# One run of attention scores over four PSUM banks, with neighbouring TensorE work regrouped

## What was changed

Scores of a block are made in one run into four banks (`pS0`, `pS1`, `pA0`, `pA1`), released together at its end; block 0 keeps the old form (`first_scores`). The run stands before the third group of the last layer, whose groups then come in two pairs around it. The scorer's output moves from `pA1` to `pB0`, with the waits that this needs. The first two weighings of the values stand together behind the third hidden chunk. Ahead of the second block, attention output and pooling come before the pair products of the second half of the expert matrices, four filler matmuls go, and ScalarE copies in another order; in that step it also copies the values before the exponentials.

```diff
--- before.py
+++ after.py
@@ -171,7 +171,7 @@
         pooled = ctx.enter_context(nc.psum_tensor("pooled", [P, Q4, 512], F32))
         pA0, pA1, pS0, pS1 = (pooled[:, q, :] for q in range(Q4))
         pV, pB0, pB1, pB2 = (bank(n) for n in ("pV", "pB0", "pB1", "pB2"))
-        pS = [pS0, pS1]
+        pS, SC = [pS0, pS1], [pS0, pS1, pA0, pA1]
         GIN = [pB1, pB2, pS0, pS1]
         WOUT = [[pB1, pA0, pB0, pB2], [pB1, pS0, pB0, pB2]]
 
@@ -524,7 +524,7 @@
                 act.activation(aT[:, :], pA1[:, :], ACT.Copy).then_inc(aT_sb, 1)
 
             def expert_out(half, j):
-                act.wait_ge(weff_ps, Q4 * half + j + 1)
+                act.wait_ge(weff_ps, 2 * Q4 if half == 1 else j + 1)
                 act.activation(weff[:, 2 * j:2 * j + 2, 2 * half:2 * half + 2, :].rearrange("p k c d -> p c k d"),
                                WOUT[half][j][:, :].rearrange("p (c k d) -> p c k d", c=2, k=2),
                                ACT.Copy).then_inc(weff_sb, 1)
@@ -585,11 +585,11 @@
             spread_weights(1)
             act.wait_ge(prep, P_PRODUCTS)
             weight_highs(N_I, W_I, F)
+            x2_high(0)
+            expert_out(1, 2)
             expert_out(1, 0)
             expert_out(1, 1)
-            expert_out(1, 2)
             expert_out(1, 3)
-            x2_high(0)
 
             def step_of(n, last, next_block=True):
                 queries(n)
@@ -598,10 +598,13 @@
                     tanh(n + 1)
                 if last is not None:
                     token_major(last)
+                if last is None:
+                    values(n)
                 if next_block:
                     l0_exps(n + 1)
                 exps(n, 0)
-                values(n)
+                if last is not None:
+                    values(n)
                 exps(n, 1)
                 relu(n - 1, 0)
                 relu(n - 1, 1)
@@ -648,11 +651,13 @@
                     last = mm(pV[S * q:S * q + S, 0:P], w1_s[:, 0:A0], rows[:, :, q, :], start=True, stop=True)
                 last.then_inc(h_ps, 1)
 
-            def scorer_out(i):
+            def scorer_out(i, ps=pB0):
 
                 at(pe, th_sb, i + 1)
-                at(pe, q_sb, i)
-                mm(pA1[:, 0:P], vblk[:, :], th[:, :], start=True, stop=True).then_inc(s_ps, 1)
+                if ps is pB0:
+                    at(pe, low_sb, 2 * (i - 2) + 1)
+                    at(pe, x3n_sb, i - 2)
+                mm(ps[:, 0:P], vblk[:, :], th[:, :], start=True, stop=True).then_inc(s_ps, 1)
 
             def first_pooling():
 
@@ -669,6 +674,7 @@
                 at(pe, ld_xN, 16 * (i + 1))
                 at(pe, spread_sb, Q4 * i)
                 at(pe, k_sb, i)
+                at(pe, sc_sb, G * i)
                 for g in range(G):
                     last = mm(pA0[:, P * g:P * g + P], xN[:, g, :], poolP[:, g, :], start=True, stop=True)
                 last.then_inc(pool_ps, 1)
@@ -694,12 +700,29 @@
             def by_head(ps):
                 return ps[:, :].rearrange("p (h g t) -> p h g t", h=H4, g=G)
 
-            def scores(i, pair):
+            def scores(i):
+
+                at(pe, q_sb, i + 1)
+                at(pe, k_sb, i + 1)
+                at(pe, g_sb, FC * (i - 1))
+                at(pe, sc_sb, HG * i)
+                pe.sem_inc(sc_begun, 1)
+                last = [None] * HG
+                for g in range(G):
+                    for q in range(Q4):
+                        row = slice(P * g + S * q, P * g + S * q + S)
+                        for hg in range(HG):
+                            k = slice(S * hg, S * hg + S)
+                            last[hg] = mm(by_head(SC[hg])[S * q:S * q + S, :, g, :], qT[k, row], kb[k, :, row],
+                                          start=True, stop=True)
+                for hg in range(HG):
+                    last[hg].then_inc(sc_ps, 1)
+
+            def first_scores(i, pair):
 
                 if pair == 0:
                     at(pe, q_sb, i + 1)
                     at(pe, k_sb, i + 1)
-                    at(pe, g_sb, FC * (i - 1))
                 at(pe, sc_sb, HG * i + 2 * pair)
                 pe.sem_inc(sc_begun, 1)
                 last = [None, None]
@@ -762,6 +785,8 @@
                 if c == 2:
 
                     at(pe, x3n_sb, i - 1 if isinstance(i, int) and i == NBLK - 1 else i)
+                    if not (isinstance(i, int) and i >= NBLK - 2):
+                        at(pe, l0_step, L0_STEPS * (i + 2) + 1)
                 if c == 3:
                     at(pe, hid_sb, FC * i + 1)
                 parts3(HID[c][:, :], weight(N_I, c), whole(x2p), True, False)
@@ -912,7 +937,7 @@
             scorer_in(0)
             keep_busy(2, pS0, x2p[0])
             pe.wait_ge(vblk_sb, 1 + Q4)
-            scorer_out(0)
+            scorer_out(0, pA1)
             keep_busy(12, pS0, x2p[0])
             first_pooling()
             keep_busy(2, pV, x2p[0])
@@ -924,12 +949,12 @@
             pe.wait_ge(ld_cols, 16)
             prepare_wo()
             keep_busy(3, pS0, x2p[0])
-            scores(0, 0)
+            first_scores(0, 0)
             keep_busy(3, pA0, x2p[0])
             prepare_wi()
             prepare_last_bias()
             keep_busy(4, pA0, x2p[0])
-            scores(0, 1)
+            first_scores(0, 1)
             keep_busy(3, pA0, x2p[0])
             base_out(0, 0)
             out_factor()
@@ -939,7 +964,7 @@
             pe.wait_ge(th_sb, 2)
             weigh(0, 0)
             pe.wait_ge(aT_sb, 1)
-            scorer_out(1)
+            scorer_out(1, pA1)
             base_out(0, 2)
             base_out(0, 3)
             pairs_out(0)
@@ -950,13 +975,10 @@
             weigh(0, 3)
             base_out(1, 2)
             base_out(1, 3)
+            attn_out(0)
+            pe.wait_ge(weff_sb, 2)
+            pooling(1)
             pairs_out(1)
-            pe.wait_ge(w_high, 2)
-            attn_out(0)
-            pe.wait_ge(weff_sb, 5)
-            pooling(1)
-            pe.wait_ge(weff_sb, 6)
-            keep_busy(4, pS0, ffn_p[0])
 
             def step_of(n, last, next_block=True):
 
@@ -965,9 +987,11 @@
                 queries(n)
                 keys(n)
                 if last is None:
-                    pe.wait_ge(weff_sb, 2 * Q4)
+                    pe.wait_ge(weff_sb, Q4 + 1)
+                    pe.wait_ge(w_high, 2)
                     pe.wait_ge(w_low, 1)
                     low(n - 1)
+                    pe.wait_ge(weff_sb, 2 * Q4)
                 if last is not None:
                     token_major(last)
                 if next_block:
@@ -979,22 +1003,20 @@
                     keep_busy(4, pB2, ffn_p[0])
                 if next_block:
                     scorer_out(n + 1)
+                scores(n)
                 if last is not None:
                     final(last, 2)
-                scores(n, 0)
-                if last is not None:
                     final(last, 3)
                 values(n)
                 if last is None:
                     pe.wait_ge(w_low, 3)
                 hidden(n - 1, 0)
                 hidden_expert(n - 1, 0)
-                scores(n, 1)
                 hidden(n - 1, 1)
                 hidden_expert(n - 1, 1)
-                weigh(n, 0)
                 hidden(n - 1, 2)
                 hidden_expert(n - 1, 2)
+                weigh(n, 0)
                 weigh(n, 1)
                 hidden(n - 1, 3)
                 hidden_expert(n - 1, 3)
@@ -1108,12 +1130,12 @@
                 assert PREP_VEC[0] == P_FBIAS
 
 
-            def pool_weights(i, part):
+            def pool_weights(i, part, ps=pB0):
                 n = L0_STEPS * i
                 if part == 0:
                     at(dve, s_ps, i + 1)
                     stt(l0s[:, :, :], masked[:, bass.ds(G * i, G), :], NEG,
-                        pA1[:, 0:P].rearrange("p (g l) -> p g l", g=G), ALU.mult, ALU.add).then_inc(l0_step, 1)
+                        ps[:, 0:P].rearrange("p (g l) -> p g l", g=G), ALU.mult, ALU.add).then_inc(l0_step, 1)
                     at(dve, l0_step, n + 1)
                     dve.tensor_reduce(l0m[:, :], l0s[:, :, :], AX.X, ALU.max).then_inc(l0_step, 1)
                     at(dve, l0_step, n + 2)
@@ -1150,14 +1172,14 @@
                     cols_s[:, C_HEAD:C_HEAD + H4].unsqueeze(2).to_broadcast([P, H4, TOK]),
                     ALU.add, ALU.mult).then_inc(k_sb, 1)
 
-            def score_max(i, g):
+            def score_max(i, g, banks=SC):
                 t = G * i + g
                 if g == 0:
                     at(dve, bias_sb, 3 * i)
                 at(dve, sc_ps, t + 1)
                 at(dve, ex_sb, t - 1)
                 stt(sc[:, g % 2, :, :].rearrange("p (h g) t -> p h (g t)", h=H4),
-                    pS[g % 2][:, :].rearrange("p (h t) -> p h t", h=H4), SCALE,
+                    banks[g][:, :].rearrange("p (h t) -> p h t", h=H4), SCALE,
```

(12 more changed lines are left out.)

## The program it belongs to

```python
x = x + L0(x)   # scores = tanh(x W1 + b1) v; masked softmax over tokens; pooled / count
x = x + L1(x)   # 16 heads of 8: softmax(Q K^T * scale + bias) V, then Wo
x = x + L2(x)   # relu(x Wi + low rank + expert of the row), then Wo + low rank + expert
x = x + L3(x)   # gelu(x fc1 + b), then fc2 (96 columns) beside the row's expert (32 columns)
```

## The kernel as it stood

| what | before |
|---|---|
| median of three runs | 261.66 us (261.25 to 266.24) |
| the profiled execution's own time | 262.47 us |
| its span in the profile | 260.7 us |
| TensorE busy | 248.1 us, 95% |
| VectorE busy | 186.5 us, 72% |
| ScalarE busy | 137.7 us, 53% |
| GpSimd busy | 120.2 us, 46% |
| TensorE's share of the chain that ended last | 84% |

### One profiled run, no edit

How to read it: one execution, slowest core, us unless ns; L and a number is a source line. 1 busy time by engine, 2 the same in 40 slices (tenths; PEclk the granted TensorE clock), 3 DMA queues, 4 the chain that set the end, 5 groups by cost and what they waited for, 6 DMA issues and landing times.

```text
span 260.7 us, 12683 instructions
## 1 busy us (share of the span) xinstructions
PE 248.1 (95%) x4866; PEld 184.0 (71%) x4866; DVE 186.5 (72%) x349; ACT 137.7 (53%) x253; POOL 120.2 (46%) x242
## 2 busy tenths in 40 slices
PE   7899999888999999999999999999999999988994
PEld 5575556666687867787777768686878587857983
DVE  4879877874878877888878787878787878562031
ACT  3075563374628745673748382757196437542250
POOL 5867513454516452554445443536154436455330
PEclk9999999999999999999999999999999999999999
DMA  6979304640355216530554045603554541165011
GB/s 184 381 236 266 83 3 162 237 173 5 100 212 204 100 24 238 204 140 0 211 208 184 0 164 204 236 0 121 201 203 177 215 174 43 57 230 205 3 43 43
DMA packets 27326, 38.27 MB, mean 147 GB/s; under 512 B 10769, under 2 KB 11537, under 8 KB 27170
## 3 DMA queue, kind: packets, MB, share of 16 engines
q1 hardware_dynamic: 26578, 36.99, 39.7%
q10 hardware_dynamic: 720, 0.89, 1.3%
HBM read 10.60 MB, written 2.10 MB: 49 GB/s over the span
## 4 chain that ended last, share of the span: by engine, by line
PE 84%; DVE 8%; ACT 3%; issue 2%; DMA 2%; POOL 0%; ACTq 0%; DVEq 0%; POOLq 0%
PE pB L783 12%; PE pB L866 9%; PE pB L736 7%; PE pB L740 6%; PE pooled L711 6%; PE pB L737 6%; PE pooled L679 5%; PE pV L726 4%; PE pV L691 3%; PE pooled L673 3%; PE pV L732 2%; PE pooled L640 2%; PE pB L818 2%; DMA cols_s<-cols_dram 2%; PE pB L843 1%
## 5 line engine op out<-in xcount | busy, mean ns | idle before, releaser
L403 POOL COPY rw<-e3t_s 128x128 f32 x128 | 38.6, 302 | 55.1 <-issue 51.2
L382 POOL TENSOR_TENSOR sc<-sc,rmax 128x512 f32<-128x512 f32 x32 | 33.6, 1051 | 49.8 <-DVE rmax L1164 49.8
L783 PE MATMUL pB<-rwo,hid 128*32 128x128 f32 x1024 | 33.6, 275 | 1.2 <-issue 1.2
L507 ACT ACTIVATE ex<-sc 128x512 f32<-128x512 f32 x32 | 20.2, 630 | 27.2 <-POOL sc L382 26.7
L783 PEld LDWEIGHTS pB<-rwo,hid 128*32 128x32 f32 x1024 | 26.6, 109 | 5.1 <-issue 4.0
L1159 DVE SCALAR_TENSOR_TENSOR sc<-pooled,bias 128x512 f32<-128x512 f32 x32 | 21.7, 678 | 11.3 <-PE pooled L711 9.7
L413 POOL COPY rwo<-weff 128x512 f32 x32 | 21.9, 688 | 14.2 <-issue 5.6
L1170 DVE STREAM_TRANSPOSE pt<-ex 128x512 f32<-128x512 f32 x32 | 22.4, 701 | 7.2 <-ACT ex L507 7.1
L511 ACT ACTIVATE hid<-pB 128x512 f32<-128x512 f32 x32 | 18.3, 595 | 14.8 <-PE pB L740 14.6
L866 PE MATMUL pB<-rw,hT 128*32 128x128 f32 x768 | 24.4, 274 | 0.0
L1164 DVE TENSOR_REDUCE rmax<-sc 128x16 f32<-128x512 f32 x32 | 22.0, 686 | 1.1
(11 more groups left out here) (181 smaller groups left out, 521.7 us busy)
## 6 DMA issues: line engine op xcount, KB each, us to landing
rwo<-weff SPq DMA_DIRECT2D x96, 256.0 KB, 2.3
rw<-fc2t_dram SPq DMA_DIRECT2D x4, 768.0 KB, 12.3
xT<-xt_dram SPq DMA_DIRECT2D x7, 256.0 KB, 2.6
xN<-xn_dram SPq DMA_DIRECT2D x7, 256.0 KB, 2.9
out_dram<-o_s SPq DMA_DIRECT2D x7, 256.0 KB, 2.3
e3t_s<-e3t_dram SPq DMA_DIRECT2D x1, 1024.0 KB, 10.6
rwo<-ffn_w_dram SPq DMA_DIRECT2D x1, 896.0 KB, 6.3
rwo<-ffn_w_dram SPq DMA_DIRECT2D x1, 512.0 KB, 11.3
```

Source lines behind the costliest of these rows:

```text
L382: pool.tensor_tensor(sc[:, g % 2, :, :], sc[:, g % 2, :, :], rmax[:, g % 2, :].unsqueeze(2).to_broadcast([P, H, S]), ALU.subtract).then_in ...
L403: pool.tensor_copy(rw[:, r, :, SHARED:D], e3t_s[:, bass.ds(e, 1), :, :].rearrange("p o c n -> p (o c) n"))\
L783: last = mm(pB2[S * q:S * q + S, P * g:P * g + P], hid[:, c, tok], rwo[:, Q4 * g + q, c, :], start=(c == 0), stop=(c == FC - 1))
```

## Measured

The kernel needs nearly the same time, 0.36% less.

The kernel after takes 260.53 us (median of seven runs, 260.2 to 260.9); the ratio to the kernel before is 0.9964, with a 95% interval of 0.9951 to 0.9977, or about 0.9 us. The span in the profile is 258.7 us; that of before came from an execution 0.8 us above its median, so the spans differ by more (2.0 us) than the times do. Some executions run several us longer at a lower granted clock (of the kernel before, two of seven); ratios and their intervals leave them out.

What follows compares the result with a forecast made beforehand. The prediction took TensorE's gapless stream to bound the kernel: 261.7 us less 7.8 (six passes at 1.3) less 1.8 in the second block gave 252.1 us. It predicted 252.3 us, range 249 to 257.5.

Steps and rivals of the forecast that it cites:

- the stream to shrink by 1.3 us: TensorE's steady pass: four joins save 0.5 to 0.6 us, joined scores 0.8; together 1.3 us a pass, 7.8 in six.
- No wait of size: Before the moved-up scores: keys, needed 1 us earlier, end at 128.98 us, the scorer's matmul at 128.97, so no sizeable wait.
- Joined scores at 1.4 us, a saving of 0.8: Scores of a block in one run of 128 records: between 1.1 and 2.0 us, taken as 1.4, saving 0.8.
- Four joins at 0.16 us each: Last layer, two of hidden chunks, weighings: each join saves about 0.16 us, the four 0.5 to 0.6 us a pass.
- The one release of all four banks comes no later for VectorE than the first pair's did: End of the joined scores: VectorE gets all four banks no later than the first pair before (131.07 us).
- 1.8 us in the second block: Second block: two 1.0 us waits (scores' reading, values) go or shrink, earlier attention output starts it earlier; saves 1.8 us.
- The named way to no gain: Steady pass: joined scores at the old rate, second weighing waits about 1 us for transposed exponentials; ends at 260 us.

## Afterwards

### Why the prediction was wrong

The forecast was 252.3 us, 9.4 us less than before. The kernel took 0.9 us less. The forecast put the pass on TensorE's stream alone, took the stream to shrink by 1.3 us, and saw no new wait. The stream shrank by two thirds of that, and the step without waits was false.

**The main cause.** Joining did shorten TensorE's stream, by 0.9 us a pass, and 0.84 us of it came back as two waits for VectorE: 0.59 us ahead of the scores (from the scorer's matmul to the scores 1.01 us, before 0.42) and 0.25 us ahead of the last low-rank matmul. So a pass takes 27.48 us where it took 27.53. VectorE's chain from the end of a pass to the keys of the next was hidden before by the third last-layer group (1.01 us), which stood ahead of the scores. Before, the keys ended 0.01 us behind the scorer's matmul; now they end 0.30 us behind it, although TensorE itself lost 0.25 us on the way, so VectorE's chain is 0.54 us longer. It is longer because TensorE's earlier finish moved VectorE's operations onto GpSimd's: the x2 remainder starts 1.36 us earlier in the trace (149.30 instead of 150.66 us) and GpSimd's addition only 0.77 us earlier (148.69 instead of 149.46 us), so the two now overlap. With eight of GpSimd's copies a block cut short both waits went, a pass took 26.64 us, 0.84 us less, and the kernel 257.58 us. With half of the keys left out a pass fell to 27.03 us and the kernel to 258.1 us, while the same cut left the pass before the change at 27.5 us. Both edits show that VectorE's chain sets the pass now, and the second that the keys did not before.

**What the gain came from.** The 2.0 us between the two profiled spans are 1.0 us up to the start of the third block and 1.0 us in the last pass of the loop (28.16 us before, 27.20 after). There the overlap went the other way round: the x2 remainder took 1.33 us beside GpSimd's addition before the change (1.24 us in the kernel before with half of the keys) and 0.68 us ahead of it after. That half of the gain is an alignment that the forecast did not speak of, and so luck. The profiled execution before was 0.8 us above its median; where those 0.8 us lie is not shown.

**"No wait of size" ahead of the scores.** This is the step that failed. It compared the end of the keys in the old trace (128.98 us) with the end of the scorer's matmul (128.97 us) and took a tie for safe. A tie means that whatever lengthens the one side is bare at once, and VectorE's side grew by 0.54 us. Even a tie would not have been free: in the trace after, the scores start 0.29 us behind the end of the keys. The x2 remainder went from 0.68 to 0.98 us and the cast of the low-rank part from 0.43 to 0.65 us, because they now run beside GpSimd's addition and copies. With the lighter GpSimd work they were back at 0.68 and 0.43 us, and the low-rank remainder, 0.99 us before and 1.06 after, took 0.69 us. The masking of the low-rank part, which stands ahead of the cast and is fed from PSUM, stayed at 0.69 us in all of these. The Trainium skill states in "SBUF — State Buffer", section "Who interferes with whom", that a VectorE instruction with two SBUF inputs contends with a GpSimd instruction that reads SBUF, that copies and casts can contend too, and that one with at most one SBUF input otherwise does not. The traces agree: the remainders and the cast took longer beside GpSimd's work, and the operation fed from PSUM did not.

**Joined scores at 1.4 us, a saving of 0.8.** Mis-sized, a choice between bounds of 1.1 and 2.0 us: they took 1.83 us, a saving of 0.34 from two runs of 1.09. A record costs 14 ns (1.83 us over 128) where it cost 17, though twice as many strips of the array are in use. With half of the columns the run still took 1.50 us. So the time went mostly with the number of matmuls and less with their columns. The Trainium skill gives a speed-up of 10.6 for sixteen tiles in "TensorE: Matmul & The Clock Gate", section "Measured speedup vs the span model", short of sixteen; the trace here agrees that more tiles do not pay in full: twice the strips made the scores 1.19 times as fast (2.18 over 1.83 us).

**Four joins at 0.16 us each.** Near in the sum (forecast 0.5 to 0.6 us, though four times 0.16 is 0.64), wrong in the parts. The last layer's pair saved 0.14 us (2.02 to 1.88), as forecast; the three hidden chunks saved 0.43 us (4.72 to 4.29); the joined weighings saved nothing (0.82 us where two took 0.40 each). The measured 0.14, 0.43 and 0.34 us make the 0.9.

**The one release of all four banks comes no later for VectorE than the first pair's did.** Wrong, by the same wait: counted from the start of the projections the scores were through after 7.18 us (130.38 - 123.20), the first pair before after 6.86 us (131.07 - 124.21). Without the 0.59 us of waiting they would have been earlier.

**1.8 us in the second block.** Too high: the block began 1.13 us earlier, but it then took 29.08 us where it had taken 28.97. The two old waits of 1.0 us (for VectorE's reading of the first scores, and for the values) went, and new ones came: 1.03 us ahead of the scorer's matmul, which shares its bank with the low-rank part now, and 1.63 us ahead of the two weighings, the second of which stands right behind the first and waits for its exponentials. In the profiled execution the granted clock then averaged 0.60 between 54.0 and 58.3 us, mostly the lower level of 1.2 GHz, and the hidden chunk there took 2.75 us instead of 1.58. Filler matmuls in the idle time kept the clock up and brought no gain clear of noise (260.89 us, ratio 0.9951 against 0.9964, intervals overlap); a pause of 0.73 us had come up behind them. The seven executions of the kernel after say the same: the three with a mean clock of 1.000 took 260.2 to 260.8 us, the four with 0.993 took 260.5 to 260.9. So the lost clock decided little of the time.

**The named way to no gain** (scores at the old rate, and about 1 us a pass of waiting for transposed exponentials ahead of the second weighing, ending at 260 us) was near in time but not in mechanism. The scores did run nearer to the old rate; the second weighing waited only in the second block, and in the loop it was the wait for the keys, which the forecast had ruled out, that took the gain. That the exponentials stand close behind showed when the scores were put back by one group: the keys' wait went, the second weighing waited 0.40 us, a pass took 27.93 us and the kernel 262.73 us.

Still open is a pause in the second block's last group of output rows: 1.18 us in the kernel before, 0.73 us with the filler, 1.09 us with half of the score columns, under 0.3 us in the kernel after; the profile names no releaser for it. Since the kernel before has it and the kernel after hardly does, the lengths of the second block do not compare the order of work alone. In these three traces with the pause TensorE goes on 2.5 to 2.7 us after a transfer on the profile's instruction queue begins (at 59.46, 58.00 and 58.30 us). The loading of code is thus a candidate; no run tests it.

### What to carry to other kernels

When an engine's stream has no gap, look up for each group that moves how much work stood between it and the data that it waits for; work moved from in front of a consumer uncovers the producer's chain, and a tie in the old trace is a wait in the new one. Size the joining of small matmuls by the time of a record in runs of the same shape and not by the width of the array. And when one engine's pass gets shorter, check which operations of two other engines will then fall on each other.

### What the runs showed of the hardware

VectorE operations with their inputs in SBUF took longer beside GpSimd's work: a remainder of 128x512 0.98 us, in one pass 1.33 us, instead of 0.68, and a cast 0.65 us instead of 0.43. Where GpSimd worked at another time or did less they took 0.68 and 0.43 us; an operation fed from PSUM kept its 0.69 us.

Idle time of 1.45 us on TensorE was followed by a fall of the granted clock to a mean of 0.60 over the next 4.3 us in the kernel after and by none in the run with half of the score columns, with the same busy time (0.55 of 2.00 us) ahead of it. What tells the two apart the traces do not show.
